# A graph network on one core: attention edges packed by step and stored as columns, with the output product moved to the attention node stage

## The chip, the core and the metric

The kernel runs on one core of one Trainium2 chip. A core has TensorE (PE, matmuls), VectorE (DVE), ScalarE (ACT), GpSimd (POOL) and SyncE (SP, which only issues transfers), and 16 DMA engines that move data between the chip's memory and the core. The metric is device time in microseconds of one execution, lower is better. Each engine runs its own list of instructions in order; semaphores hold one engine for another.

## The reference, cut to what matters

Four graph layers follow each other on 50,000 nodes of 128 features and 50,000 edges sorted by destination `dst`. The change is in the second one, a sparse attention:

```
K = (x @ Wk.T + bk);  V = (x @ Wv.T + bv);  Q = x              # 8 heads of 16
scores = sum(K[src] * Q[dst], -1) / 4
e = exp(scores - segment_max(scores, dst)[dst])
attn = e / (segment_sum(e, dst)[dst] + 1e-16)
out = segment_sum(V[src] * attn, dst)                           # one row for each node
h_attn = out @ Wo.T + bo
h = batchnorm(x + h_attn) ...
```

Because edges are sorted by `dst`, the edges of one node are a run of neighbours. The kernel keeps one sum for each run (`att_runs`), and the node stage spreads these sums to the nodes that have edges.

## The kernel before, in words

Edges and nodes are worked in 98 steps of 512 (four tiles of 128). `build` calls eleven stages one after the other, with a barrier of all engines between them. Two of them and some tables matter here.

**Attention edges** (`attention_edges`, instruction names e_..., 1344 to 2123 us). One loop over n is unrolled for every engine; at n each engine works on step n, n-1, ... of a long pipeline. Front half: POOL gathers 512 source rows (e_hs), ACT loads the destination rows (e_hd), PE turns both and makes K (e_k), DVE spreads the destination (e_hdt) and multiplies (e_kq), PE makes the scores of a group of 14 steps in one bank (e_s). Then come, once for each group, twelve short softmax steps on DVE, ACT and PE (e_x). Back half, from n = 30: PE makes V (e_v, L1518), DVE weights it (e_pv, L1342), DVE makes a 0/1 matrix `pick` of which run each edge belongs to (L1365, L1368), PE packs (e_p, L1528), DVE joins a run that crosses a border (`carry_step`, L1310 and L1312), ACT adds bv (e_att, L1419), PE multiplies with Wo (e_r, L1510), ACT copies out (e_packed, L1413), SP stores rows of runs (L1163). So n = 0 to 29 has the front half alone, n = 30 to 97 both, n = 98 to 133 the back half alone.

Packs are by half a step: edges 0 to 255 and 256 to 511 each have a pick 256 wide, a carry and a store of 256 rows of 512 bytes. Each store starts at the run where its half starts (a number read by `starts_of`) and waits for the store before it, since a store's unused rows are overwritten by the next.

There is one PSUM bank each for e_hs, e_hd, e_k, e_v, e_p and e_r. DVE's order within n is e_kq, e_hdt, e_pv, carry, the group's softmax step if any, pick. PE's order is e_s, e_hs, e_k, e_hd, e_r, e_v, e_p, e_x.

**Attention nodes** (`attention_nodes`, names n_..., 2124 to 2358 us). For each step SP and ACT load two blocks each of 128 run rows (n_runs), SP loads the step's node rows (n_h), PE turns these (L1660) and spreads the runs with a 0/1 matrix (n_t, L1668), ACT adds bo (n_own, L1688), DVE makes the matrix (L1630), the sum (n_tt, L1641) and statistics (L1648), ACT stores n_tt for 73 of the 98 steps; the other 25 stay in SBUF. Loads have four buffers, PSUM two banks for each use.

`prepare` makes the tables once: the run slot of each edge, which edges share the run at a border (`tail`), and whether a half continues a run (`halves`).

Of the kernel before, what the change touches and what calls it, by code (L numbers as in the profile page):

```python
# [16 lines left out]
P = 128  # L17
D = 128
# [356 lines left out]
def prepare(nc, size, a, scratch, out, k):  # L375

    S = size.steps
    with Phase(nc, "prep") as ph:
# [48 lines left out]
        halves = ph.sb("halves", [S, 2 * HALVES])  # L427
# [24 lines left out]
        def _(sp):  # L452
# [31 lines left out]
            sp.dma_start(scratch["halves"], halves[:, :]).then_inc(stored, 16)  # L484
# [71 lines left out]
        def _(dve):  # L556
# [75 lines left out]
            for h in range(HALVES):  # L632
                half = slice(h * HALF, (h + 1) * HALF)
                dve.tensor_scalar(run_slot[:, half], runs[:, half], runs[:, h * HALF:h * HALF + 1], 1.0, ALU.subtract,
                                  ALU.add)
                end = dve.tensor_scalar(tail[:, half], runs[:, half], runs[:, (h + 1) * HALF - 1:(h + 1) * HALF], None,
                                        ALU.is_equal)
            done(end)
            done(dve.tensor_scalar(halves[:, 0:HALVES], first[:, ::HALF], -1.0, 1.0, ALU.mult, ALU.add))
            dve.tensor_tensor(place_last[:, :], run_slot[:, :], last[:, :], ALU.mult)  # L640
            done(dve.tensor_tensor(halves[:, HALVES:2 * HALVES], halves[:, 0:HALVES], tail[:, ::HALF], ALU.mult))
# [425 lines left out]

def attention_edges(nc, size, a, scratch, k):
# [10 lines left out]
    with Phase(nc, "e1") as ph:  # L1079
        idx, idx_in = ph.sb("idx", [P, S, 2 * TILES], I32), ph.sem("idx_in")  # L1080
        half, half_in = ph.sb("half", [P, S, 2 * HALVES]), ph.sem("half_in")
# [10 lines left out]
        pick, pick_ready = ph.made("pick", [P, TILES, HALF])  # L1092
        att, att_ready = ph.made("att", [D, ROWS])
        packed, packed_ready = ph.made("packed", [P, TILES, D], 6)
# [4 lines left out]
        v_done, pack_done, out_done, carry_done = (ph.sem(n) for n in ("v_done", "pack_done", "out_done", "carry_done"))  # L1099
# [31 lines left out]
        ps_hs, ps_hd, ps_k, ps_v, ps_p, ps_r = (ph.ps(n) for n in ("hs", "hd", "k", "v", "p", "r"))  # L1131
# [18 lines left out]
        STEPS = S + 36  # L1150

        @block.sync
        def _(sp):
            sp.dma_start(idx[:, :, :], scratch["idx"].rearrange("p (s c) -> p s c", s=S)).then_inc(idx_in, 16)
            sp.dma_start(half[:, :, :].rearrange("p s c -> p (s c)"),
                         scratch["halves"].rearrange("s c -> (s c)").partition_broadcast(P)).then_inc(half_in, 16)
# [8 lines left out]
            sp.wait_ge(placed, HALVES * 16 * S)  # L1165
# [10 lines left out]
        def _(dve):  # L1176
# [21 lines left out]
            dve.wait_ge(half_in, 16)  # L1198
# [100 lines left out]
            def carry_step(j):  # L1299

                g, t = divmod(j, GROUP)
                dve.wait_ge(pack_done, j + 1)
                if t == 0 and g:
                    dve.wait_ge(factor_spread, g)
                    done(dve.tensor_copy(factor_col[:, :], ps_x[:, factor_at:factor_at + 1]))
                    done(dve.tensor_tensor(held[0][:, :], held[0][:, :], factor_col[:, :], ALU.mult))
                for h in range(HALVES):
                    own = flat(ps_p)[:, h * HALF:(h + 1) * HALF]
                    new = carry[(j * HALVES + h) % 3]
                    dve.scalar_tensor_tensor(new[:, :], held[0][:, :], half[:, j, HALVES + h:HALVES + h + 1],  # L1310
                                             own[:, HALF - 1:HALF], ALU.mult, ALU.add)
                    done(dve.scalar_tensor_tensor(own[:, 0:1], held[0][:, :], half[:, j, h:h + 1], own[:, 0:1],  # L1312
                                                  ALU.mult, ALU.add))
                    held[0] = new
                dve.sem_inc(carry_done, 1)

            for n in range(STEPS):
# [44 lines left out]
                if 0 <= j < S:  # L1362
                    dve.wait_ge(at(row_in, j), moved(j, j))
                    for t in range(TILES):
                        dve.tensor_scalar(at(pick, j)[:, t, 0:HALF - 1], k.place_row[:, 0:HALF - 1],  # L1365
                                          at(row, j)[:, RUN_SLOT * TILES + t:RUN_SLOT * TILES + t + 1].bitcast(F32), None,
                                          ALU.is_equal)
                    dve.tensor_copy(at(pick, j)[:, :, HALF - 1], values(at(row, j), TAIL)).then_inc(pick_ready, 1)  # L1368

        @block.scalar  # L1370
        def _(act):
# [12 lines left out]
            for n in range(STEPS):  # L1384
# [23 lines left out]
                j = n - 34  # L1408
                if 0 <= j < S:
                    act.wait_ge(out_done, j + 1)  # L1410
                    if j >= 6:
                        act.wait_ge(placed, (j - 5) * HALVES * 16)
                    act.activation(at(packed, j)[:, :, :], ps_r[:, :, :], ACT.Copy).then_inc(packed_ready, 1)  # L1413
                j = n - 32
                if 0 <= j < S:
                    act.wait_ge(carry_done, j + 1)
                    if j >= 2:
                        act.wait_ge(out_done, j - 1)
                    act.activation(at(att, j)[:, :], flat(ps_p), ACT.Identity, bias=k.bv[:, :]).then_inc(att_ready, 1)  # L1419
# [31 lines left out]
        def _(pe):  # L1451
# [22 lines left out]
            for n in range(STEPS):  # L1474
# [29 lines left out]
                j = n - 33  # L1504
                if 0 <= j < S:
                    pe.wait_ge(att_ready, j + 1)
                    if j:
                        pe.wait_ge(packed_ready, j)
                    for t in range(TILES):
                        ins = pe.matmul(ps_r[:, t, :], at(att, j)[:, t * P:(t + 1) * P], k.wo[:, :], start=True, stop=True)  # L1510
                    ins.then_inc(out_done, 1)
# [9 lines left out]
                if 0 <= j < S:  # L1521
# [4 lines left out]
                    for t in range(TILES):  # L1526
                        h = t // HALVES
                        ins = pe.matmul(flat(ps_p)[:, h * HALF:(h + 1) * HALF], at(pv, j)[:, t, :], at(pick, j)[:, t, :],  # L1528
                                        start=(t % HALVES == 0), stop=(t % HALVES == HALVES - 1))
# [64 lines left out]
def attention_nodes(nc, size, scratch, k, held):  # L1594

    S = size.steps
    with Phase(nc, "n1") as ph:
        h1, h1_in = ph.loaded("h1", [P, TILES, D])
        runs, low_in = ph.loaded("runs", [P, TILES, D])
        high_in = ph.dma_sems("high_in")  # L1600
# [4 lines left out]
        turned, spread_done, stats_done = ph.sem("turned"), ph.sem("spread_done"), ph.sem("stats_done")  # L1605
        ps_h, ps_t = ph.banks("h"), ph.banks("t")
# [3 lines left out]
        def _(sp):  # L1610
            def body(i, u):
                if live(i, S):
                    begins = starts_of(nc, k, i, HALVES, HALVES)
                    if begun(i - 4):
                        sp.wait_ge(spread_done, i - 3)
                    for t in range(HALVES):
                        sp.dma_start(at(runs, u)[:, t, :], scratch["att_runs"][bass.ds(begins[t], P), :]
                                     ).then_inc(at(low_in, u), 16)
                    if begun(i - 4):
                        sp.wait_ge(turned, i - 3)  # L1620
                    sp.dma_start(flat(at(h1, u)), rows_of(scratch["h1"], i)).then_inc(at(h1_in, u), 16)
            each_step(body, S, 0)
# [30 lines left out]
        def _(pe):  # L1653
            def body(i, u):
                if live(i, S):
                    pe.wait_ge(at(h1_in, u), moved(i, u))
# [5 lines left out]
                    pe.wait_ge(at(low_in, u), moved(i, u, HALVES))  # L1662
                    pe.wait_ge(at(high_in, u), moved(i, u, HALVES))
                    pe.wait_ge(pick_ready, i + 1)
                    if begun(i - 2):
                        pe.wait_ge(tt_ready, i - 1)
                    for t in range(TILES):
                        ins = pe.matmul(at(ps_t, u)[:, t, :], at(runs, u)[:, t, :], at(pick, u)[:, t, :], start=True,  # L1668
                                        stop=True)
                    ins.then_inc(spread_done, 1)  # L1670
            each_step(body, S, 0)

        @block.scalar
        def _(act):
            def body(i, u):
                if live(i, S):
                    begins = starts_of(nc, k, i, 2 * HALVES, HALVES, ACT_ENGINE)
                    if begun(i - 4):
                        act.wait_ge(spread_done, i - 3)
                    for t in range(HALVES):  # L1680
                        act.dma_start(at(runs, u)[:, HALVES + t, :], scratch["att_runs"][bass.ds(begins[t], P), :]
                                      ).then_inc(at(high_in, u), 16)
                j = i - 3
                if live(j, S):
                    act.wait_ge(turned, j + 1)
                    if begun(j - 2):
                        act.wait_ge(tt_ready, j - 1)
                    act.activation(at(own, u - 3)[:, :, :], at(ps_h, u - 3)[:, :, :], ACT.Identity, bias=k.bo[:, :]  # L1688
                                   ).then_inc(own_ready, 1)
                j = i - 5  # L1690
                if live(j, S) and not stays(j):
                    act.wait_ge(tt_ready, j + 1)
# [1047 lines left out]
```

## Time and profile before

| what | value |
|---|---|
| median of 3 runs | 5549.26 us (5548.88 to 5553.06) |
| profiled execution: span | 5553.0 us |
| the first of the three runs | 5553.06 us |
| attention edges, first DVE instruction to the next stage's | 1344.5 to 2123.8 us |
| attention nodes | 2123.8 to about 2358 us |
| busy over the span | PE 69%, DVE 70%, ACT 35%, POOL 55% |

The stages run in sequence, so a stage's own time counts, and what bounds it differs: the page's slices show PE at 9 tenths and DMA at 6 in the attention edges, and DMA at 9 tenths in the attention nodes. The engine that is busy all the time in a stage, or the chain that comes back to itself in each step, sets its time. The chain that ended last covers only the end of the program and tells nothing of these two stages.

### The profile page before, as it was taken

How to read it: one execution, taken by the hardware profiler on the slowest of the kernel's cores; microseconds unless marked ns; L12 is line 12 of the kernel's file. 1: busy time of each engine (PE TensorE's matmuls, PEld its weight loads, DVE VectorE, ACT ScalarE, POOL GpSimd, SP SyncE). 2: the span in 40 equal slices, each digit the busy share in tenths (PEclk: the TensorE clock that was granted, in tenths of full speed). 3: DMA queues.
4: the chain of work that ended last, by engine and by line, in shares of the span. 5: the costliest groups of instructions: out<-in, count | busy, mean ns of one | idle time of the engine just before them, and what ended most of it. 6: DMA issues, size and time to landing. Idle time of an engine off the chain costs nothing. (4 is left out here: it accounts for less than half of the span.)

```text
span 5553.0 us, 78447 instructions
## 1 busy us (share of the span) xinstructions
PE 3832.7 (69%) x16966; PEld 2540.9 (46%) x16966; DVE 3883.1 (70%) x12531; ACT 1958.3 (35%) x4351; POOL 3037.0 (55%) x2764
## 2 busy tenths in 40 slices
PE   2767744332799996699755578878566798888830
PEld 1545533332477775544455566667422343333310
DVE  4766658884588876756655556666498788888756
ACT  1555523332122222255555522222166333333310
POOL 3666627776776600000377768888700677777730
PEclk9998865555899999999877779898799899999965
DMA  8666657774666627966676667777599111111149
GB/s 291 141 140 145 144 143 234 219 214 149 177 184 180 182 57 228 303 206 210 213 224 213 214 141 131 130 129 132 95 346 321 37 32 37 40 42 44 45 159 366
DMA packets 912565, 921.62 MB, mean 166 GB/s; under 512 B 164711, under 2 KB 615031, under 8 KB 912111
## 3 DMA queue, kind: packets, MB, share of 16 engines
q1 hardware_dynamic: 528378, 525.51, 32.9%
q10 hardware_dynamic: 251957, 246.40, 13.1%
q0 software_dynamic: 131904, 146.31, 13.0%
q14 instruction: 237, 1.94, 0.1%
q8 instruction: 89, 1.46, 0.1%
HBM read 525.03 MB, written 426.96 MB: 171 GB/s over the span
## 5 line engine op out<-in xcount | busy, mean ns | idle before, releaser
L689 POOL DMA_INDIRECT at_first_table<-n_h,n_first_edge x784 | 803.0, 1024 | 1124.8 <-POOLq L688 937.5
L2582 PE MATMUL e_m<-e_by_rel,rel_w 128*128 128x512 f32 x1568 | 718.3, 613 | 0.0
L678 POOL DMA_INDIRECT e_xs<-x_table,e_idx x392 | 377.1, 962 | 421.1 <-POOLq L677 307.1
L678 POOL DMA_INDIRECT e_x<-x,e_idx x392 | 410.3, 1047 | 247.6 <-POOLq L677 176.9
L678 POOL DMA_INDIRECT e_hs<-h_table,e_idx x392 | 420.7, 1073 | 176.4 <-POOLq L677 92.0
L2496 DVE SCALAR_TENSOR_TENSOR e_by_rel<-e_y,e_part_t 128x512 f32<-128x512 f32 x784 | 476.2, 679 | 32.6 <-PE e_y L2597 25.5
L689 POOL DMA_INDIRECT rel_sum_table<-e_res,scat_placed x392 | 396.7, 1012 | 149.6 <-POOLq L677 71.4
L2582 PEld LDWEIGHTS e_m<-e_by_rel,rel_w 128*128 128x128 f32 x1568 | 302.8, 199 | 346.1 <-issue 346.1
L970 PE MATMUL n_m<-n_mean,n_pick 128*128 128x129 f32 x784 | 204.8, 442 | 343.4 <-DVE n_pick L1035 343.4
L268 ACT ACTIVATE e_norm_std<-e_norm_moments,eps 128x4 f32<-128x4 f32 x196 | 58.3, 297 | 977.9 <-DVE e_norm_moments L260 977.9
L292 ACT ACTIVATE n_h<-n_x,n_norm_shift,n_norm_rstd 128x128 f32<-128x128 f32 x684 | 280.8, 482 | 311.0 <-issue 245.1
L700 POOL DMA_INDIRECT sum_table<-e_res,e_target x196 | 305.1, 1557 | 94.7 <-issue 56.7
L700 POOL DMA_INDIRECT sum_high_table<-e_res,e_target x196 | 316.9, 1617 | 61.1 <-issue 46.6
L970 PEld LDWEIGHTS n_m<-n_mean,n_pick 128*128 128x128 f32 x784 | 175.5, 329 | 372.6 <-DVE n_pick L1035 372.6
L253 DVE BATCH_NORM_STATS2 e_norm_stats<-e_x 128x6 f32<-128x128 f32 x392 | 85.4, 280 | 226.6 <-DMA e_x<-x,e_idx 226.6
L2066 PE MATMUL n_v<-ident,n_vt 128*128 128x128 f32 x392 | 85.2, 356 | 193.7 <-ACT n_vt L2032 193.0
L2294 PE MATMUL e_p<-w_node,e_hdt 128*128 128x128 f32 x784 | 121.5, 303 | 133.3 <-DVE e_hdt L2230 133.2
L893 PE MATMUL e_c<-e_res,e_pick 128*128 128x130 f32 x392 | 92.9, 323 | 161.8 <-ACT e_packed L834 158.1
L2327 PE MATMUL e_s<-e_same,e_msg 128*128 128x256 f32 x784 | 204.2, 408 | 0.0
L2269 ACT ACTIVATE e_gate<-e_g 128x512 f32<-128x512 f32 x98 | 58.5, 597 | 390.0 <-PE e_g L2307 388.2
L268 ACT ACTIVATE n_norm_std<-n_norm_moments,eps 128x4 f32<-128x4 f32 x294 | 86.2, 293 | 308.6 <-DVE n_norm_moments L260 308.1
L1528 PE MATMUL e_p<-e_pick,e_pv 128*128 128x256 f32 x784 | 187.8, 383 | 8.8 <-ACT e_att L1419 8.1
(398 smaller groups left out, 10133.0 us busy)
## 6 DMA issues: line engine op xcount, KB each, us to landing
x_table<-n_x ACTq DMA_DIRECT2D x244, 256.0 KB
n_x<-x_table SPq DMA_DIRECT2D x244, 256.0 KB
mean_runs_table<-e_packed SPq DMA_DIRECT2D x196, 130.0 KB
n_mean<-mean_runs_table SPq DMA_DIRECT2D x392, 65.0 KB
at_first_table<-zero ACTq DMA_DIRECT2D x1, 25088.0 KB, 85.4
e_edge<-edge128T SPq DMA_DIRECT2D x98, 256.0 KB
e_keep<-col_tab_table SPq DMA_DIRECT2D x196, 128.0 KB
n_x<-x SPq DMA_DIRECT2D x98, 256.0 KB
```

The source lines that it names most:

```text
L268: act.activation(at(self.std, u)[:, :], at(self.moments, u)[:, :, 1], ACT.Sqrt, bias=k.eps[:, :]).then_inc(self.std_done, 1)
L292: last = act.activation(out[:, t, :], x[:, t, :], func, bias=at(self.shift, u)[:, t:t + 1], scale=at(self.rstd, u)[:, t:t + 1])
L678: pool.indirect_dma_start(out=tile[:, t, :], out_offset=None, in_=table, in_offset=bass.IndirectOffsetOnAxis(ap=idx[:, col + t:col + t + 1 ...
L689: pool.indirect_dma_start(out=table, out_offset=bass.IndirectOffsetOnAxis(ap=idx[:, t:t + 1], axis=0), in_=tile[:, t, :], in_offset=None, ...
L700: pool.indirect_dma_start(out=table, out_offset=bass.IndirectOffsetOnAxis(ap=idx[:, t:t + 1], axis=0), in_=tile[:, t, :], in_offset=None, ...
L893: pe.matmul(ps_c[b][:, 0, :], at(pick, u - 10)[:, b, 0:P], at(res, u - 10)[:, low, :], start=True, stop=False)
L970: ins = pe.matmul(at(ps_m, u - 1)[t // HALVES][:, t % HALVES, :], at(pick, u - 1)[:, t, :], at(mean, u - 1)[:, t, 0:D + 1], start=True, st ...
L1528: ins = pe.matmul(flat(ps_p)[:, h * HALF:(h + 1) * HALF], at(pv, j)[:, t, :], at(pick, j)[:, t, :], start=(t % HALVES == 0), stop=(t % HAL ...
L2294: ins = pe.matmul(ps_p[:, t, :], at(hdt, u - 1)[:, t, :], k.w_node[:, :], start=True, stop=True)
L2327: ins = pe.matmul(flat(at(ps_s, u))[:, half], at(msg, u)[:, t, :], at(same, u - 2)[:, t, :], start=(t % 2 == 0), stop=(t % 2 == 1))
L2496: ins = dve.scalar_tensor_tensor(at(by_rel, u - 5)[:, r, :], flat(ps_y), float(r), at(part_t, u - 5)[:, :], ALU.is_equal, ALU.mult)
L2582: ins = pe.matmul(flat(at(ps_m, u - 6)), k.rel_w[:, r, :], at(by_rel, u - 6)[:, r, :], start=(r == 0), stop=(r == RELS - 1))
```

## The change

In the edge stage packs are by whole step: `pick` is up to 512 wide (tile t can only reach runs 0 to 128(t+1), so its matrix has 129, 257, 385 or 512 columns), column 0 of the pack holds the sum of the run that ends the step and the other columns the runs. There is one carry and one store for each step. The product with Wo, its PSUM bank and the copy e_packed are gone from this stage, whose loop is three n shorter; ACT's e_att (now two instructions, 511 columns and one) is stored directly, as a block of 512 columns of a table that is now [128, runs]. The block begins at the run's number, so at any multiple of 4 bytes.

In the node stage SP loads for each step four blocks of 128 columns (128 pieces of 512 bytes, one from each of 128 table rows that lie 202,752 bytes apart). PE makes the product with Wo there (n_r), ACT copies it out (n_rows), and the spreading matmul of step i-1 follows. Loads of n_h and stores of n_tt move to POOL, ACT issues no transfer any more.

```diff
+def wide_of(t):
+    return min(P * (t + 1) + 1, ROWS)
...
-        packed, packed_ready = ph.made("packed", [P, TILES, D], 6)
+        att, att_ready = ph.made("att", [D, ROWS], 6)
...
-                begins = starts_of(nc, k, w, 0, HALVES)
-                sp.wait_ge(packed_ready, w + 1)
-                for h in range(HALVES):
-                    if w or h:
-                        sp.wait_ge(placed, (w * HALVES + h) * 16)
-                    sp.dma_start(run_rows(scratch["att_runs"], begins[h], HALVES),
-                                 at(packed, w)[:, HALVES * h:HALVES * h + HALVES, :]).then_inc(placed, 16)
+                begin = starts_of(nc, k, w, 0, 1)[0]
+                sp.wait_ge(att_ready, w + 1)
+                if w:
+                    sp.wait_ge(placed, w * 16)
+                sp.dma_start(scratch["att_runs"][:, bass.ds(begin, ROWS)], at(att, w)[:, :]).then_inc(placed, 16)
...
-                for h in range(HALVES):
-                    own = flat(ps_p)[:, h * HALF:(h + 1) * HALF]
-                    new = carry[(j * HALVES + h) % 3]
...
+                new = carry[j % 3]
+                dve.scalar_tensor_tensor(new[:, :], held[0][:, :], goes_on[:, j, 1:2], ps_p[:, 0:1], ALU.mult, ALU.add)
+                done(dve.scalar_tensor_tensor(ps_p[:, 1:2], held[0][:, :], goes_on[:, j, 0:1], ps_p[:, 1:2],
...
-                        dve.tensor_scalar(at(pick, j)[:, t, 0:HALF - 1], k.place_row[:, 0:HALF - 1],
+                        wide = wide_of(t)
+                        dve.tensor_scalar(at(pick, j)[:, t, 1:wide], k.place_row[:, 0:wide - 1],
...
-                    act.activation(at(packed, j)[:, :, :], ps_r[:, :, :], ACT.Copy).then_inc(packed_ready, 1)
...
-                    act.activation(at(att, j)[:, :], flat(ps_p), ACT.Identity, bias=k.bv[:, :]).then_inc(att_ready, 1)
+                    act.activation(at(att, j)[:, 0:ROWS - 1], ps_p[:, 1:ROWS], ACT.Identity, bias=k.bv[:, :])
+                    act.activation(at(att, j)[:, ROWS - 1:ROWS], ps_p[:, 0:1], ACT.Identity, bias=k.bv[:, :]
+                                   ).then_inc(att_ready, 1)
...
-                        ins = pe.matmul(ps_r[:, t, :], at(att, j)[:, t * P:(t + 1) * P], k.wo[:, :], start=True, stop=True)
-                    ins.then_inc(out_done, 1)
...
+                    for t in reversed(range(TILES)):
+                        wide = wide_of(t)
+                        ins = pe.matmul(ps_p[:, 0:wide], at(pv, j)[:, t, :], at(pick, j)[:, t, 0:wide],
+                                        start=(t == TILES - 1), stop=(t == 0))
...
 def attention_nodes
         @block.sync
+                begins = starts_of(nc, k, i, HALVES, TILES)
+                if begun(i - 4):
+                    sp.wait_ge(product_done, i - 3)
+                for t in range(TILES):
+                    sp.dma_start(at(runs, u)[:, t, :], scratch["att_runs"][:, bass.ds(begins[t], P)]
+                                 ).then_inc(at(runs_in, u), 16)
...
+        @block.gpsimd
+                if live(i, S):
+                    if begun(i - 4):
+                        pool.wait_ge(turned, i - 3)
+                    pool.dma_start(flat(at(h1, u)), rows_of(scratch["h1"], i)).then_inc(at(h1_in, u), 16)
+                j = i - 7
+                if live(j, S) and not stays(j):
+                    pool.wait_ge(tt_ready, j + 1)
+                    pool.dma_start(cols_of(scratch["tt"], j), flat(at(tt, u - 7))).then_inc(at(tt_out, u - 7), 16)
...
+                    for t in range(TILES):
+                        ins = pe.matmul(at(ps_r, u)[:, t, :], at(runs, u)[:, t, :], k.wo[:, :], start=True, stop=True)
+                    ins.then_inc(product_done, 1)
...
+                    act.activation(at(rows, i)[:, :, :], at(ps_r, i)[:, :, :], ACT.Copy).then_inc(rows_ready, 1)
...
-    scratch["att_runs"] = table("att_runs", (R + ROWS, D))
+    scratch["att_runs"] = table("att_runs", (D, R + ROWS))
```

`prepare` makes the run slots and `tail` once for 512 columns and a table `goes_on` of two columns in place of `halves` of four.

PE in the attention edges, one n of the middle, as it stood before:

```order
L1481 MATMUL e_s<-e_kq,e_head_win 112x512
L1489 MATMUL e_hs<-ident,e_hs 128x128 x4
L1496 MATMUL e_k<-e_hst,wk 128x512
L1502 MATMUL e_hd<-ident,e_hd 128x128 x4
L1510 MATMUL e_r<-wo,e_att 128x128 x4
L1518 MATMUL e_v<-wv,e_hst 128x128 x4
L1528 MATMUL e_p<-e_pick,e_pv 128x256 x4
```

and as it stands now:

```order
L1477 MATMUL e_s<-e_kq,e_head_win 112x512
L1485 MATMUL e_hs<-ident,e_hs 128x128 x4
L1492 MATMUL e_k<-e_hst,wk 128x512
L1498 MATMUL e_hd<-ident,e_hd 128x128 x4
L1506 MATMUL e_v<-wv,e_hst 128x128 x4
L1516 MATMUL e_p<-e_pick,e_pv 128x512
L1516 MATMUL e_p<-e_pick,e_pv 128x385
L1516 MATMUL e_p<-e_pick,e_pv 128x257
L1516 MATMUL e_p<-e_pick,e_pv 128x129
```

e_r left the stage, and the four packs of 256 columns became four of 512, 385, 257 and 129.

SP in the attention nodes, one step before (TENSOR_LOAD reads the starts, ISA is an address, DMA an issue):

```order
L180 TENSOR_LOAD starts
L1617 ISA
L1617 DMA n_runs<-att_runs_table 128x128
L1617 ISA
L1617 DMA n_runs<-att_runs_table 128x128
L1621 DMA n_h<-h_table 128x512
```

and now:

```order
L180 TENSOR_LOAD starts
L1605 REGISTER_ALU
L1605 DMA n_runs<-att_runs_table 128x128
L1605 REGISTER_ALU
L1605 DMA n_runs<-att_runs_table 128x128
L1605 REGISTER_ALU
L1605 DMA n_runs<-att_runs_table 128x128
L1605 REGISTER_ALU
L1605 DMA n_runs<-att_runs_table 128x128
```

The two loads that ACT issued have come to SP, and n_h has gone to POOL.

## Rows read from the trace of the kernel before

**Rows 1.** Windows: length, busy us (instructions) by engine, clock, DMA share, GB/s.
```profile
1600.00:1940.00 340.00, 335.69 (x1976) 254.53 (x1975) 298.38 (x776) 99.96 (x173) 227.34 (x200) 1.00 0.63 181
...
2150.00:2340.00 190.00, 128.07 (x991) 113.64 (x992) 153.76 (x247) 56.35 (x82) 0.00 (x0) 0.99 0.97 312
```

**Rows 2.** Timeline, attention edges, PE in the middle: start, duration, engine, instruction.
```profile
1705.15 1.02 PE L1481 MATMUL e_s<-e_kq,e_head_win 128*112 128x512 f32 x2
...
1707.74 1.06 PE L1510 MATMUL e_r<-wo,e_att 128*128 128x128 f32 x8
...
1708.63 1.06 PE L1518 MATMUL e_v<-wv,e_hst 128*128 128x128 f32 x8
...
1709.53 1.89 PE L1528 MATMUL e_p<-e_pick,e_pv 128*128 128x256 f32 x8
...
1711.26 1.02 PE L1481 MATMUL e_s<-e_kq,e_head_win 128*112 128x512 f32 x2
```

**Rows 3.** Timeline, same stage: e_pv on DVE at the same place of two groups.
```profile
1677.41 0.69 DVE L1342 TENSOR_TENSOR e_pv<-e_v,e_weight_t 128x512 f32<-128x512 f32 x1 [0.72 <-PE e_p L1528]
...
1687.82 0.66 DVE L1342 TENSOR_TENSOR e_pv<-e_v,e_weight_t 128x512 f32<-128x512 f32 x1
...
1770.54 0.69 DVE L1342 TENSOR_TENSOR e_pv<-e_v,e_weight_t 128x512 f32<-128x512 f32 x1 [0.72 <-PE e_p L1528]
```

**Rows 4.** Timeline, same stage's tail: the chain from one pack to the next.
```profile
2057.42 1.97 PE L1528 MATMUL e_p<-e_pick,e_pv 128*128 128x256 f32 x8 [0.68 <-ACT e_att L1419]
...
2059.52 0.69 DVE L1342 TENSOR_TENSOR e_pv<-e_v,e_weight_t 128x512 f32<-128x512 f32 x1 [1.66 <-PE e_p L1528]
2060.13 0.21 DVE L1310 SCALAR_TENSOR_TENSOR e_carry<-e_carry,e_half,e_p 128x1 f32<-128x1 f32 x1
...
2060.51 0.21 DVE L1310 SCALAR_TENSOR_TENSOR e_carry<-e_carry,e_half,e_p 128x1 f32<-128x1 f32 x1
...
2060.95 0.69 ACT L1419 ACTIVATE e_att<-e_p,bv 128x512 f32<-128x512 f32 x1 [3.18 <-DVEq L1315]
...
2061.78 1.97 PE L1528 MATMUL e_p<-e_pick,e_pv 128*128 128x256 f32 x8 [0.29 <-ACT e_att L1419]
```

**Rows 5.** Groups by form, whole span: busy us, mean ns of one, idle before.
```profile
L1365 DVE TENSOR_SCALAR e_pick<-place_row,e_row 128x255 f32<-128x255 f32 x392 | 111.3, 344 | 4.5
...
L803 DVE TENSOR_SCALAR e_pick<-place_row,e_row 128x256 f32<-128x256 f32 x196 | 71.0, 362 | 0.0
L803 DVE TENSOR_SCALAR e_pick<-place_row,e_row 128x128 f32<-128x128 f32 x196 | 65.1, 332 | 5.3 <-DMA e_row<-row_tab_table 4.9 <-PE e_c L897 0.4
...
L1869 DVE TENSOR_SCALAR ff_counts<-ff_counts,ff_carry 98x512 f32<-98x512 f32 x8 | 3.8, 470 | 0.0
```

**Rows 6.** The same view, ACT: an operation on four columns.
```profile
L268 ACT ACTIVATE n_norm_std<-n_norm_moments,eps 128x4 f32<-128x4 f32 x294 | 86.2, 293 | 308.6 <-DVE n_norm_moments L260 308.1 <-issue 0.3
```

**Rows 7.** Timeline, the end of attention edges and the start of attention nodes.
```profile
2091.49 29.55 SPq L1163 DMA_DIRECT2D att_runs_table<-e_packed  x15
...
2109.01 1.97 PE L1528 MATMUL e_p<-e_pick,e_pv 128*128 128x256 f32 x8 [0.81 <-ACT e_att L1419]
...
2123.78 2.50 DVE L1630 TENSOR_TENSOR n_pick<-place_row,local 128x512 f32<-128x512 f32 x4 [12.04 <-PEq L235]
```

**Rows 8.** DMA queues, 2150 to 2340 us: SP's, packets, MB, share of 16 engines.
```profile
q1 hardware_dynamic: 35363, 32.19, 53.6%
```

**Rows 9.** SP's DMA queue, 5350 to 5540 us, pieces of 2 KB alone.
```profile
q1 hardware_dynamic: 23644, 43.07, 61.6%
```

**Rows 10.** SP's DMA queue, 800 to 1300 us (mean nodes).
```profile
q1 hardware_dynamic: 66022, 48.73, 39.6%
```

**Rows 11.** Waits, 2150 to 2340 us: engine, line, released by, us in total, times, longest.
```profile
PE n_h L1660 <- DMA n_h<-h_table: 60.5, 69, 2.8
```

**Rows 12.** Timeline, 772 to 800 us: SP issues four loads of run rows for each step.
```profile
777.87 4.38 SPq L937 DMA_DIRECT2D n_mean<-mean_runs_table  x8
...
783.79 1.88 SPq L937 DMA_DIRECT2D n_mean<-mean_runs_table  x4
```

**Rows 13.** Groups by form, whole span: transfers that POOL issues.
```profile
L689 POOL DMA_INDIRECT at_first_table<-n_h,n_first_edge x784 | 803.0, 1024 | 1124.8 <-POOLq L688 937.5 <-issue 170.8 <-DVE n_first_edge L1021 11.0
```

More of the change, by code:

```diff
@@ L633, in _ @@
                 half = slice(h * HALF, (h + 1) * HALF)
[L634 to L641, printed above, removed]
+                end = dve.tensor_scalar(place_last[:, half], runs[:, half], runs[:, h * HALF:h * HALF + 1], 1.0,
+                                        ALU.subtract, ALU.add)
+            dve.tensor_scalar(tail[:, :], runs[:, :], runs[:, ROWS - 1:ROWS], None, ALU.is_equal)
+            dve.tensor_scalar(goes_on[:, 0:1], first[:, 0:1], -1.0, 1.0, ALU.mult, ALU.add)
+            done(dve.tensor_scalar(run_slot[:, :], runs[:, :], runs[:, 0:1], 1.0, ALU.subtract, ALU.add))
+            dve.tensor_tensor(place_last[:, :], place_last[:, :], last[:, :], ALU.mult)
+            done(dve.tensor_tensor(goes_on[:, 1:2], goes_on[:, 0:1], tail[:, 0:1], ALU.mult))
             done(dve.tensor_scalar(inv_deg[:, :], inv_deg[:, :], carry[:, 1, RELS:RELS + 1], None, ALU.max))
@@ L1611, in body, with _ @@
             def body(i, u):
+                begins = starts_of(nc, k, i, HALVES, TILES)
[4 more added lines that the diff above has]
+                                 ).then_inc(at(runs_in, u), 16)
+            each_step(body, S, 0)
+        @block.gpsimd
+        def _(pool):
+            def body(i, u):
                 if live(i, S):
-                    begins = starts_of(nc, k, i, HALVES, HALVES)
                     if begun(i - 4):
[L1615 to L1622, printed above, removed]
+                        pool.wait_ge(turned, i - 3)
[4 more added lines that the diff above has]
+                    pool.dma_start(cols_of(scratch["tt"], j), flat(at(tt, u - 7))).then_inc(at(tt_out, u - 7), 16)
+            each_step(body, S, 7)
+            for u in range(SLOTS):
+                if not stays(u):
+                    pool.wait_ge(tt_out[u], all_moved(S, u))
         @block.vector
@@ L1661, in body @@
                     ins.then_inc(turned, 1)
[L1662 to L1666, printed above, removed]
+                j = i - 1
+                if live(j, S):
+                    pe.wait_ge(rows_ready, j + 1)
+                    pe.wait_ge(pick_ready, j + 1)
+                    if begun(j - 2):
+                        pe.wait_ge(tt_ready, j - 1)
                     for t in range(TILES):
-                        ins = pe.matmul(at(ps_t, u)[:, t, :], at(runs, u)[:, t, :], at(pick, u)[:, t, :], start=True,
+                        ins = pe.matmul(at(ps_t, j)[:, t, :], at(rows, j)[:, t, :], at(pick, j)[:, t, :], start=True,
                                         stop=True)
                     ins.then_inc(spread_done, 1)
-            each_step(body, S, 0)
+            each_step(body, S, 1)
         @block.scalar
@@ L1676, in body @@
                 if live(i, S):
[L1677 to L1688, printed above, removed]
-                                   ).then_inc(own_ready, 1)
-                j = i - 5
-                if live(j, S) and not stays(j):
-                    act.wait_ge(tt_ready, j + 1)
-                    act.dma_start(cols_of(scratch["tt"], j), flat(at(tt, u - 5))).then_inc(at(tt_out, u - 5), 16)
-            each_step(body, S, 5)
-            for u in range(SLOTS):
-                if not stays(u):
-                    act.wait_ge(tt_out[u], all_moved(S, u))
+                    act.wait_ge(product_done, i + 1)
+                    if begun(i - 2):
+                        act.wait_ge(spread_done, i - 1)
+                    act.activation(at(rows, i)[:, :, :], at(ps_r, i)[:, :, :], ACT.Copy).then_inc(rows_ready, 1)
+                    act.wait_ge(turned, i + 1)
+                    if begun(i - 2):
+                        act.wait_ge(tt_ready, i - 1)
+                    act.activation(at(own, i)[:, :, :], at(ps_h, i)[:, :, :], ACT.Identity, bias=k.bo[:, :]
+                                   ).then_inc(own_ready, 1)
+            each_step(body, S, 0)
 class BatchNorm:
```

66 lines of the change are left out of this document (26 added, 40 removed).

## The prediction

> **What bounds it now.** I read the slices of the page first, to see that the two stages of the change differ, then windows over each. In the attention edges' middle PE is busy 335.7 of 340 us at full clock, DVE 88%, DMA 63%; in the attention nodes DMA is at 0.97 and 312 GB/s, PE at 67%, DVE at 81% [rows 1]. So the reader is to see a stage set by PE and a stage set by transfers; in the second PE waits for n_h 60.5 us of 190 [rows 11]. The timeline comes next, since it gives PE's price for each part of a step: from e_s to e_s 6.11 us, of which e_r has 0.89 (to the start of e_v) and e_p 1.73 (to the next e_s) [rows 2]. Fourteen steps take 93.13 us rather than 14 x 6.11 = 85.5: the other 7.6 are the softmax matmuls and waits for DVE, which paces the one step that takes 10.41 [rows 3]. In the tail no front half covers the back half, and the period, 4.36 us, is a closed chain: e_p, e_pv, two carries, e_att, next e_p [rows 4].
>
> **Edges, the middle (n = 30 to 97, 68 steps).** Removed from PE: e_r, 0.89. Added: e_p has 512+385+257+129 = 1283 columns for 1024; 1.73 x 1283/1024 = 2.17, so +0.44. Net -0.45 a step, -30.6 us if PE stays the bound. DVE: the second carry goes, 0.38 (from carry to carry, rows 4); pick changes from four of 0.344 (1.38) to 128, 256, 384 and 511 columns, 0.33+0.36+0.42+0.47 = 1.58, the third taken between its neighbours [rows 5]. So DVE sheds 0.18 a step where PE sheds 0.45. In the step that DVE paces, and the one that catches up behind it, PE's gain is mostly lost; I give back 0.8 us a group, 4 us for five groups. Left: -27. ACT loses e_packed and gets a second, one-column e_att: it isn't the bound, and its issues of loads follow e_att as before. SP's two chained stores become one; a store takes 1.97 us in the tail [rows 7], and twice that would still be inside a step of 5.7, so it is hidden.
>
> **Edges, the tail (about 27 steps on that chain).** e_p +0.44, carry -0.38, and the second e_att stands between the packs. The trace has no one-column e_att. It can't cost less than nothing nor more than the 0.29 us of the smallest ACT operation that the rows show [rows 6]; as two in a row overlap in part I take half, 0.15. Period 4.57, +0.21 x 27 = +6 us. PE's e_r, which vanishes here too, was not on the chain.
>
> **Edges, the end.** Before: from the last e_p to the next stage's first instruction 14.77 us; SP's fifteen stores take 29.55 us, so the last issue ends at 2121.04, 2.74 before the next stage [rows 7]. Now e_p 2.41, 0.13 to DVE, 0.44 for one carry, 0.98 for e_att, one store of 256 KB, and then 1.1 (2.74 and the issue's 0.37, less a store's 1.97). The store lies between 1.97 and 3.94, one and two of today's; I take 2.6, nearer to one, since the number of pieces falls from 512 to 128. Sum 7.7: -7 us. Stage: -27 + 6 - 7 = -28, with bounds -15 (DVE takes all but 0.18 a step: 12 for 27) and -35 (nothing given back, no cost of the second e_att).
>
> **Nodes.** A step is 190/82 = 2.32 us (82 n_own on ACT, rows 1) and holds 2.32 x 0.97 x 16 = 36 us of DMA engine time. Bytes and pieces stay: 512 of 512 bytes, 128 of 2 KB for n_h, 128 for n_tt in three of four steps. Changed is where the 512-byte pieces begin. Prices: SP's queue with 2 KB pieces alone has 61.6% of 190 x 16 us for 43.07 MB, 89 ns each [rows 9]. In the attention nodes SP moves one third of its bytes in run rows; 53.6% is 1629 us, less 10,480 x 89 ns leaves 696 us for 20,960 pieces: 33.2 ns each [rows 8]. The only pieces here that don't begin at a multiple of 512 bytes and are read in bulk are mean nodes' rows of 520: 39.6% of 8000 us is 3168, less 11,806 x 89 ns, leaves 2117 us for 47,215: 44.8 ns [rows 10]. At that price a step has 512 x 11.6 ns = 5.9 us more, 0.37 over 16 engines: 2.69, and +36 us over 98 steps. Lower bound of the added cost nothing (alignment free), upper twice, 0.74. I take the row's own.
>
> The Trainium skill (DMA: Bandwidth & Descriptors, How a descriptor splits into AXI transactions) speaks against this change: a piece that doesn't start on a 256-byte boundary also fetches what lies between that boundary and its start. By it a 512-byte piece goes from 16 beats of 32 bytes to about 20 on average, an estimate of 33.2 x 1.25 = 41.5 ns, 0.27 us a step, and a total near no change; the rows of 520 bytes agree in sign and are dearer.
>
> SP's issue comes into reach: mean nodes issue four loads and their starts in the same way, 4.38 us for two steps of which 2 x 1.88 are issues, so 0.62 for starts and 2.50 a step [rows 12]. It is below 2.69 and hidden, but is a floor. PE gains a product of 0.89 a step (as e_r) on 128.07/82 = 1.56 busy: about 2.45, hidden too, with little room. POOL gets 1.75 issues a step; its nearest row is an indirect transfer of 128 pieces at 1.02 us [rows 13], so 1.8 us, hidden; bounds nothing and 1.3 with the gap between two. One more product and copy before the first output and a later store at the end: +2. Stage: +38.
>
> **Sum.** -28 + 38 = +10 us against the profiled execution's own 5553.0 (nothing of note lies around it: the first run has 5553.06). That run is 3.8 above the median of 5549.26; the difference carries over: 5559. `prepare` swaps a few operations of under half a microsecond: nothing.
>
> **Rivals.** (B) Alignment is free and SP's issue is the floor: 2.50 a step, +18 + 2 in the nodes, -8 in all: 5541. For it: the 520-byte row doesn't tell an odd start from an odd length. Against: its price, a third above the aligned one.
> (C) Slower: the store of n_tt now closes a loop. POOL issues it for step j only behind the n_h load of j+7, which waits until j+4 is turned; DVE's sum of j+4 needs that buffer, n_own of j+6 needs the sum, the turn of j+8 needs n_own. Two issues at 1.3, the store's time, 0.7 each for sum and copy and 0.4 for the turn make 4.4 plus the store, for four steps. It decides when a store takes over 4 x 2.69 - 4.4 = 6.4 us. Unloaded it is 2 [rows 7]; behind two loads in its queue, 768 KB at half of 312 GB/s, 4.9 + 2 = 6.9. With 7.6 the step is 3.0: +67 + 2 - 28 = +41: 5590. For it: DMA share near 1 and one POOL queue for both. Against: today's store, with five steps' lag on ACT, hardly shows.
> (D) DVE takes the edges over: 0.18 a step for 0.45 gives -12 in place of -27, +25 in all: 5574. For it 88% and the group's long step; against, PE's 99%.
> (E) Alignment free and column loads issued faster than 2.32 a step: nodes +2, in all -26: 5523.
> That the change does not do what it says is excluded by the order, where e_r is gone from the stage.
>
> **How the numbers follow.** Chances: forecast 0.40, B 0.28, C 0.17, D 0.08, E 0.07. The forecast's own range is 5549 to 5569. The range runs from B's low side, short of E, to just past C: 5530 to 5594. No change is what a measurement of this kernel can't tell from it, 0.2% or 11 us (5538 to 5560). Slower by more: C, D and 0.15 of the forecast, 0.40. Faster by more: E, 0.13 of B and 0.03 of the forecast, 0.23. The rest, 0.37, within.
>
> **What would show it.** In the profile after, e_pv at equal places of two groups 87.5 to 88.5 us apart (93.13 now); tail period near 4.6; the next stage some 7 us closer to the last e_p. In the nodes: 2.69 a step with DMA at 0.95 or more and SP's pieces near 45 ns confirms the step that carries the sign; DMA below 0.9 with SP issuing without a gap is B; DVE's n_tt waiting for the DMA of tt_table is C. A 14-step distance above 90 is D. The forecast is wrong if the node stage gains or loses more than 15 us against 272.

## Result, and the profile after

The changed kernel takes 5588.4 us (median of 4 runs, 5578.59 to 5593.22) against 5549.07 us (4 runs, 5545.89 to 5553.06): ratio 1.007, 95% interval 1.0056 to 1.0084, so slower by 0.7%. Ratios are of fast runs alone; one of e1's ten, at 7993.7 us, is not among them. The forecast was 5559, range 5530 to 5594. Its sum came out too low by 29 us, and the step that failed is the one that carried the sign, what sets the node stage. By stages of the two profiled executions (first DVE instruction to the next stage's first):

| stretch | before, us | after, us | difference | forecast |
|---|---|---|---|---|
| up to attention edges | 1344.5 | 1349.9 | +5.4 | 0 |
| attention edges | 779.3 | 743.9 | -35.4 | -28 |
| attention nodes | 234.1 | 305.0 | +70.9 | +38 |
| all behind them | 3195.1 | 3192.5 | -2.6 | 0 |
| span | 5553.0 | 5591.4 | +38.4 | +10 |

The first line tells nothing of the change: in e2, e4, e7 and e8, whose code up to there is that of after, the edges begin at 1334.8, 1329.2, 1350.9 and 1361.0. Code that stays the same also bounds what can be read from one stage: the edges of after take 739.9 to 745.6 us in the runs that keep them (e1 to e6 and e9 to e12), its nodes 301.6 and 300.9 in e7 and e8.

The windows of after, in the columns of [rows 1]; the first is the edges' middle, the second the nodes:

```profile
1600.00:1940.00 340.00, 335.97 (x1676) 222.55 (x1675) 308.19 (x718) 87.87 (x184) 230.95 (x205) 1.00 0.62 191
2150.00:2340.00 190.00, 154.39 (x1278) 146.86 (x1279) 120.49 (x192) 75.03 (x128) 59.55 (x112) 0.99 0.86 245
```

The edges are still PE's (336 of 340 us). The nodes are no longer anyone's on this view: PE 81%, DVE 63%, DMA fallen from 0.97 to 0.86. Either an engine that the view doesn't count is full, or a chain of waits sets the step. The waits of the same stretch (us in total, times, longest) say for what the rest waits:

```profile
POOL n_h L1615 <- PE n_h L1667: 127.9, 63, 3.4
ACT n_rows L1688 <- PE n_r L1661: 115.1, 64, 3.3
DVE n_tt L1642 <- PE n_t L1676: 50.7, 45, 3.4
PEld n_r L1661 <- DMA n_runs<-att_runs_table: 43.2, 40, 2.2
PE n_r L1661 <- DMA n_runs<-att_runs_table: 35.7, 36, 2.0
```

POOL, ACT and DVE wait for PE, and PE for the run columns, in 36 to 40 of 64 steps. DVE's wait for the store of n_tt, rival C's sign, is 2.1 us in all. Who is late with the run columns stands in SP's list. First its issues over the whole node stage and its reads of starts from 2130 to 2339 us (count, duration in ns as min/median/max, first and last start), then two reads of neighbouring steps:

```profile
L1605 SPq DMA_DIRECT2D n_runs<-att_runs_table x392: 332/333/1454, 2094.8 to 2382.8; - x196
...
L180 SPq TENSOR_LOAD <-starts x71: 298/867/1744, 2130.5 to 2338.6; - x71
...
L180 SPq TENSOR_LOAD <-starts x1: 304/304/304, 2165.6 to 2165.6; - x1
...
L180 SPq TENSOR_LOAD <-starts x1: 867/867/867, 2167.9 to 2167.9; - x1
```

From the first of the 392 issues to the last are 288 us, 2.95 us a step. Step by step in the trace, four issues with their register instructions take 1.99 us from the first start to the last end, and 0.96 passes to the next step's first issue, of which the read of starts is 0.75 (mean). SP reaches a step's first issue 5.8 us (median) behind the start of the product that frees its buffers, so it doesn't wait for a buffer: it is simply busy. Both kinds of read stood in the kernel before already, in SP's list of mean nodes, from which the forecast took its price:

```profile
L180 SPq TENSOR_LOAD <-starts x1: 310/310/310, 779.9 to 779.9; - x1
...
L180 SPq TENSOR_LOAD <-starts x1: 863/863/863, 782.8 to 782.8; - x1
```

The queues of [rows 8] in after:

```profile
q0 software_dynamic: 8971, 29.38, 48.2%
q1 hardware_dynamic: 36986, 16.85, 37.3%
```

37.3% of 190 x 16 us is 1134 us for 16.85 MB / 512 = 32,910 pieces: 34.5 ns, not 44.8.

At the stage's end DVE waits 6.66 us behind its last statistics for the next stage, 1.09 before. POOL's last store of n_tt, issued at 2390.31, has moved its bytes by 2392.3; what the other engines then wait for is POOL, which stands in one instruction of the barrier (DRAIN, L232) for 5.29 us:

```profile
2093.84 2.50 DVE L1631 TENSOR_TENSOR n_pick<-place_row,local 128x512 f32<-128x512 f32 x4 [4.46 <-PEq L235]
...
2390.31 0.54 POOL L1619 DMA_DIRECT2D tt_table<-n_tt  x1 [1.69 <-DVE n_tt L1642]
...
2398.88 2.81 DVE L1707 BATCH_NORM_AGGREGATE ff_bn_mv<-bn_stats 128x2 f32<-128x588 f32 x1 [6.66 <-PEq L235]
```

```profile
L232 POOLq DRAIN  x1: 5290/5290/5290, 2392.8 to 2392.8; - x1
```

It takes 5.29 us in each run in which POOL issues this stage's transfers, and does not hold the barrier in the kernel before or in e5, e6 and e9, where POOL issues none there (DVE's wait is 0.83 to 1.09 us in these). Why it takes so long isn't shown.

The edges: e_pv at the places of [rows 3], and a tail step as in [rows 4]:

```profile
1684.10 0.66 DVE L1341 TENSOR_TENSOR e_pv<-e_v,e_weight_t 128x512 f32<-128x512 f32 x1
...
1771.62 0.66 DVE L1341 TENSOR_TENSOR e_pv<-e_v,e_weight_t 128x512 f32<-128x512 f32 x1
...
2035.44 2.40 PE L1516 MATMUL e_p<-e_pick,e_pv 128*128 128x512 f32 x8
...
2039.02 0.69 ACT L1413 ACTIVATE e_att<-e_p,bv 128x511 f32<-128x511 f32 x1 [3.72 <-DVEq L1314]
2039.60 0.26 ACT L1414 ACTIVATE e_att<-e_p,bv 128x1 f32<-128x1 f32 x1
...
2040.00 2.40 PE L1516 MATMUL e_p<-e_pick,e_pv 128*128 128x512 f32 x8
```

Fourteen steps take 87.5 us (93.1 before), a tail step 4.56 (4.36 before).

### The profile page after: what moved, and what is told of

Read it like the earlier page. It is cut to its first block and busy times, and to the rows that moved or that the text cites. A ratio compares the mean times of both kernels' runs of the same rounds, so it can differ in the third digit from the quotient of the medians.

```text
span 5591.4 us, 77858 instructions
## 1 busy us (share of the span) xinstructions
PE 3873.5 (69%) x16966; PEld 2538.5 (45%) x16966; DVE 3862.3 (69%) x12335; ACT 1974.1 (35%) x4449; POOL 3120.7 (56%) x2935
## 5 line engine op out<-in xcount | busy, mean ns | idle before, releaser
L2493 DVE SCALAR_TENSOR_TENSOR e_by_rel<-e_y,e_part_t 128x512 f32<-128x512 f32 x784 | 476.3, 680 | 35.4 <-PE e_y L2594 28.5
L699 POOL DMA_INDIRECT sum_table<-e_res,e_target x196 | 305.0, 1556 | 94.7 <-issue 57.9
L1615 POOL DMA_DIRECT2D n_h<-h_table x98 | 52.7, 538 | 374.3 <-PE n_h L1667 192.9
L1516 PE MATMUL e_p<-e_pick,e_pv 128*128 128x257 f32 (+3 forms) x784 | 232.1, 439 | 5.8 <-ACT e_att L1414 4.5
L1815 PE MATMUL ff_m<-ff_hb,ff 128*128 128x512 f32 x392 | 186.1, 598 | 16.9 <-ACT ff_hb L1794 16.9
```

Source lines behind the costliest of these rows:

```text
L699: pool.indirect_dma_start(out=table, out_offset=bass.IndirectOffsetOnAxis(ap=idx[:, t:t + 1], axis=0), in_=tile[:, t, :], in_offset=None, ...
L1516: ins = pe.matmul(ps_p[:, 0:wide], at(pv, j)[:, t, :], at(pick, j)[:, t, 0:wide], start=(t == TILES - 1), stop=(t == 0))
L1815: ins = pe.matmul(flat(at(ps_m[n], u)), k.ff1[:, n, :], flat(at(hb, u)), start=True, stop=True)
L2493: ins = dve.scalar_tensor_tensor(at(by_rel, u - 5)[:, r, :], flat(ps_y), float(r), at(part_t, u - 5)[:, :], ALU.is_equal, ALU.mult)
```

## Experiments

The theory after this profile: SP's own list of instructions sets the node stage. Its rivals: unaligned pieces (the forecast), POOL's queue, and a start held in a register that makes the transfer itself slow. Different executions of the kernel before ran from 5532 to 5577 us in these sessions, so runs are compared by stage.

| run | node stage, us | SP's step, us | SP behind the buffer's product, us | PE busy | DMA |
|---|---|---|---|---|---|
| changed kernel | 305.0 | 2.95 | 5.8 | 0.81 | 0.86 |
| e1 starts padded | 275.7 | 2.64 | 4.1 | 0.90 | 0.94 |
| e2 split 3 + 1 | 269.9 | 2.60 | 4.1 | 0.91 | 0.95 |
| e3 fixed, aligned | 237.7 | 2.24 | 1.3 | 1.00 | 1.00 |
| e4 fixed, unaligned | 234.6 | 2.22 | 1.2 | 1.00 | 1.03 |
| e5 padded, ACT's queue | 263.1 | 2.59 | 4.7 | 0.90 | 0.93 |
| e6 ACT's queue alone | 303.0 | 3.00 | 6.8 | 0.82 | 0.83 |
| e9 as e5, starts rounded | 266.0 | 2.61 | 4.5 | 0.89 | 0.89 |
| e10 fixed, distinct, aligned | 234.8 | 2.21 | 1.1 | 1.00 | 1.00 |
| e11 fixed, distinct, unaligned | 238.2 | 2.25 | 1.1 | 1.00 | 1.02 |
| e12 padded, split 3 + 1 | 245.4 | 2.32 | 2.4 | 0.97 | 0.99 |

The last two columns are the windows' shares from 2150 us to 2340 (changed kernel), 2270 (e3, e4) and 2310 (others). The fourth is the median from the start of PE's product of step i-4 to SP's first issue of step i; some 1.1 us is the least, the product itself.

**e1, starts padded.**

```diff
-        starts_tab = ph.sb("starts_tab", [S, HALVES + TILES], I32)
+        starts_tab = ph.sb("starts_tab", [S, 2 * TILES], I32)
...
-                begins = starts_of(nc, k, i, HALVES, TILES)
+                begins = starts_of(nc, k, i, TILES, TILES)
```

> The table of starts gets rows of 8 words in place of 6, so that the four starts of a node step begin at a multiple of 16 bytes in each step; all else is as in the changed kernel. Theory (SP's own list of instructions sets the node stage: four issues and one read of starts, 2.95 us a step, and the read takes 0.30 us in odd steps and 0.87 or more in even ones because the four words straddle a 16-byte border there): reads fall to 0.30, SP's step to 2.5, the node stage from 305 to about 262 us, the total to 5546. If the read alternates for another reason: stage 305, total 5588. Rival (pieces that begin anywhere cost DMA time, as forecast): stage 305, total 5588.

Ratio to the kernel before 1.0013 (1.0002 to 1.0024). SP's reads:

```profile
L180 SPq TENSOR_LOAD <-starts x74: 293/303/1059, 2131.7 to 2325.5; - x74
```

The alternation is gone, the stage falls by 29 us with bytes, pieces and queues unchanged. So the read counts on the path, and the rival (no change, since the pieces stay unaligned) falls. The stage missed the expected 262: 2.64 a step for 2.5, as reads average 0.41. The mean nodes read the padded table too, and their stage hardly moves: 562.5 us for 565.7.

**e2, one load of four issued by ACT.**

```diff
-                for t in range(TILES):
+                for t in range(3):
                     sp.dma_start(at(runs, u)[:, t, :], ...
...
+                        act.dma_start(at(runs, u)[:, 3 + t, :], scratch["att_runs"][:, bass.ds(begins[t], P)]
```

> In the node stage ACT issues one of the four loads of run columns, three steps ahead of its own work, and SP three; table of starts as in the changed kernel. Theory (SP's list is the bound): SP's step falls by one issue of 0.50 to 2.45, and PE's work (2.4) or DMA (41 us of engine time over 16 engines, 2.55) is the bound: node stage about 262 us, total 5546. Rival (pieces that begin anywhere cost DMA time): bytes and pieces are the same, stage 305, total 5588.

Ratio 0.9997 (0.9986 to 1.0009). One issue less shortens the stage by 35 us. SP's step is 2.60 and not 2.45: a read of three words never has the short form.

```profile
L180 SPq TENSOR_LOAD <-starts x77: 662/679/1624, 2129.7 to 2328.7; - x77
```

Why some reads take up to 1.6 us (1.7 in the changed kernel) stays open.

**e3 and e4, fixed columns.**

```diff
-                begins = starts_of(nc, k, i, HALVES, TILES)
...
+                    begin = (i * 240 + t * 60) // P * P + 0        # e4: + 37
```

> The node stage's loads begin at fixed columns, all multiples of 128 (512 bytes), so there is no read of starts and every piece is aligned; the columns are not those that the nodes need, so the output is not the reference's. Theory (SP's list is the bound, alignment costs nothing): SP's step about 1.8, hidden; DMA or PE sets 2.5 a step, node stage about 260. Rival (alignment costs 0.37 us a step): also about 260, but then the next run, which is unaligned, is 36 us longer.

> As the run before, but every load begins 37 columns (148 bytes) behind a multiple of 128. Theory (alignment costs nothing): node stage within 6 us of the aligned one, pieces of 512 bytes near 34 ns in both. Rival (forecast's step): 44.8 ns for 33.2, 0.37 us a step, stage 36 us longer than the aligned one; by an estimate of 41.5 ns (the Trainium skill, DMA: Bandwidth & Descriptors, How a descriptor splits into AXI transactions) 26 us longer.

**e10 and e11**, the same with `begin = (i * TILES + t) % 214 * P + 0` and `+ 37`, since in e3 and e4 neighbouring loads often read one block.

> As e3 (fixed columns, all aligned, no read of starts), but the loads walk through the table block by block, so that no block is read again within 53 steps, where e3 often read one block twice in a row; the output is not the reference's. Theory A (alignment): node stage 238 as in e3. Theory B (register or read): 238. Theory C (different data cost more than the same again): 250 to 262.

> As e10, 37 columns (148 bytes) further on: unaligned, and no block read again. Theory A (alignment costs where the neighbouring bytes were not read just before): node stage 260 or more, 20 us above e10. Theory B: 235 as in e4. Theory C: as e10, within 6 us.

Four runs between 234.6 and 238.2 us: unaligned is 3.1 shorter in one pair, 3.4 longer in the other, which is within the 4 us by which the same nodes differ in three runs, and data that repeat or don't make no difference. Theory and rival had both put e3 near 260; it is 22 shorter, since neither PE nor DMA needs the 2.5 us a step that both took. Alignment is seen only in DMA's own time. SP's queue, 2150 to 2310 us, in e10 and then in e11:

```profile
q1 hardware_dynamic: 41004, 18.68, 41.6%
```

```profile
q1 hardware_dynamic: 40936, 18.65, 45.1%
```

Over 2560 us of engine time and 36,480 and 36,430 pieces that is 29.2 and 31.7 ns: 2.5 ns or 9% more, which 16 engines have for 0.08 us a step. It is hidden, for without reads of starts PE is full, here in e10:

```profile
2150.00:2310.00 160.00, 159.38 (x1434) 159.18 (x1433) 132.49 (x216) 88.77 (x144) 67.30 (x126) 1.00 1.00 324
```

72 steps in 160 us, 2.22 a step: PE's floor, where the forecast had 2.45. DMA's share reads 1.00 there and 1.02 in e11 as well, but PE waits for no run columns in e10 and for 1.2 us of them in e11. These runs don't tell a start from a register from the time of its read; e12 does.

**e5 and e6, n_h and n_tt issued by ACT**, with padded starts and without.

```diff
+                    act.dma_start(flat(at(h1, u)), rows_of(scratch["h1"], i)).then_inc(at(h1_in, u), 16)
...
-                    pool.dma_start(flat(at(h1, u)), rows_of(scratch["h1"], i)).then_inc(at(h1_in, u), 16)
```

> Starts in rows of 8 words as in e1, and ACT issues the loads of n_h and the stores of n_tt in place of POOL, three steps ahead and five behind. Theory (with SP's reads cheap, e1's 2.63 us a step is DMA time, 39.5 us of engine time, and pieces of 2 KB in POOL's queue cost 100 ns for the 89 of rows 9; the stage's end waits 6.7 us for POOL's last store): pieces fall to about 89 ns, 37 us of engine time, step 2.4 (PE's work is 2.35), end 1 us: node stage 240 to 250 us, total 5515 to 5522. Rival (POOL's queue costs nothing of its own; the DMA time is that of the real pieces): step stays at 2.6, stage about 262, total 5538.

> ACT issues n_h and n_tt as in e5, but starts stay in rows of 6 words. Theory (SP's list with its reads of 0.30 and 0.87 us is the bound): step 2.85 to 2.95, node stage about 295, 5 us of the gain from the end of the stage. Rival (the changed kernel's node stage is slow because POOL's queue is): stage about 250 as in e5.

e6 is the changed kernel's stage again, 303.0 (295 expected), so POOL's queue isn't the cause. e5's theory fell: its step is near e1's (2.59 for 2.64), its 2 KB pieces take 97 ns and not 89; ratio to the kernel before 0.9992 (0.9983 to 1.0001). What it gains on e1 is 12.6 us, about half of it at the stage's end, where POOL's DRAIN no longer holds the barrier:

```profile
2359.82 2.81 DVE L1704 BATCH_NORM_AGGREGATE ff_bn_mv<-bn_stats 128x2 f32<-128x588 f32 x1 [0.84 <-PEq L235]
```

**e9, e5 with starts rounded down to aligned ones.**

```diff
+            done(dve.tensor_scalar(starts_tab[:, TILES:2 * TILES], starts_tab[:, TILES:2 * TILES], 7, 7,
+                                   ALU.logical_shift_right, ALU.logical_shift_left))
```

> As e5, but each start of the node stage's loads is rounded down to a multiple of 128 columns (512 bytes), so that all pieces are aligned and loads next to each other often read the same block; the output is not the reference's. In e5 DMA is at 0.93 with 39 us of engine time a step, 2.6 us. Theory A (real starts cost DMA time for their alignment): engine time falls to 35 to 36 us, step 2.35, node stage about 240. Theory B (a start taken from a register, or its read, costs the time, wherever it points): stage 263 as in e5. Theory C (it is the number of different table rows' parts that counts, and rounding makes some of them the same): between, 245 to 258.

266.0: theory B's number. SP's pieces fall from 32.8 ns (40.1% of 2560 us for 16.01 MB) to 29.4 (35.9% for 16.02), much as between e11 and e10. DMA's share falls to 0.89 and the stage gets no shorter, so DMA was not its bound in e5 either.

**e7, four matmuls put back into the edges; e8, one e_att.**

```diff
+                if 0 <= n - 33 < S:
+                    for t in range(TILES):
+                        pe.matmul(ps_r[:, t, :], k.wo[:, :], k.wo[:, :], start=True, stop=True)
```

```diff
-                    act.activation(at(att, j)[:, 0:ROWS - 1], ps_p[:, 1:ROWS], ACT.Identity, bias=k.bv[:, :])
-                    act.activation(at(att, j)[:, ROWS - 1:ROWS], ps_p[:, 0:1], ACT.Identity, bias=k.bv[:, :]
+                    act.activation(at(att, j)[:, :], ps_p[:, :], ACT.Identity, bias=k.bv[:, :]).then_inc(att_ready, 1)
```

> The changed kernel with four extra matmuls of 128 columns in PE's list of attention edges, where e_r stood, into a PSUM bank of their own that nobody reads and that wait for nothing. Theory (PE bounds the middle and e_r was off the chain in the tail): 0.89 us more in each of some 65 middle steps less what the group's long step hides, e_pv 14 steps apart 97 to 100 us for 87.5; the tail's period unchanged at 4.56; stage 50 to 60 us longer than 744, total 5640. Rival (the gain of the middle came from the shorter chain through carry and e_att, not from PE's list): stage longer by under 20 us.

> The changed kernel with one ACT instruction of 512 columns for e_att in place of 511 and one, so the columns of the stored block stand one place off and the output is not the reference's. Theory: the second instruction costs 0.15 us in each tail step where the chain e_p, e_pv, carry, e_att closes, so the tail's period falls from 4.56 to 4.4, and nothing in the middle: stage 2 to 4 us shorter. Rival (it is hidden behind the first): period 4.56.

e7: stage 795.3, 51.4 longer, tail period 4.56 still, and fourteen steps 98.4:

```profile
1702.04 0.67 DVE L1342 TENSOR_TENSOR e_pv<-e_v,e_weight_t 128x512 f32<-128x512 f32 x1
...
1800.42 0.67 DVE L1342 TENSOR_TENSOR e_pv<-e_v,e_weight_t 128x512 f32<-128x512 f32 x1
```

PE's list sets the middle and e_r was not on the tail's chain. e8: tail period 4.41, so the second e_att costs the 0.15 that was taken, 2.0 us over the last thirteen steps (58.0 for 60.0). The stage is 1.8 us shorter, less than the runs with unchanged edges differ among themselves, so the period tells it and the stage doesn't.

**e12, padded starts, SP reads four and issues three, ACT the last.** e1's table and e2's split, and

```diff
-                begins = starts_of(nc, k, i, HALVES, 3)
+                begins = starts_of(nc, k, i, TILES, TILES)
```

> Starts in rows of 8 words; SP reads all four words (0.30 us) and issues three of the four loads, ACT reads the fourth start (0.28 us) and issues the last load three steps ahead; n_h and n_tt on POOL as in the changed kernel. Theory (SP's list of issues and reads is the bound in each version so far, at 2.95, 2.64, 2.60 and 2.59 us a step, and PE's work of 2.22 stands next): SP's list falls to 1.5 + 0.5 = 2.0, PE sets 2.25 to 2.35 a step, node stage 238 to 248 us, total 25 to 35 us below the kernel before. Rival (a start from a register makes the DMA itself slower, 39 us of engine time a step): step 2.6, stage 265 to 270, total as before.

5537.54 us against 5570.13 in the same session: ratio 0.9944 (0.9932 to 0.9956), faster than the kernel before, and so than the changed one with its 1.007. By the profiles the edges take 744.9 us for 779.3 and the nodes 245.4 for 234.1, which is 23 of the 33 us; where the rest lies isn't shown. The window and the waits, 2150 to 2310 us:

```profile
2150.00:2310.00 160.00, 155.43 (x1368) 154.10 (x1368) 126.72 (x206) 83.27 (x137) 64.48 (x121) 0.99 0.99 309
```

```profile
POOL n_h L1617 <- PE n_h L1670: 94.7, 68, 3.4
...
PEld n_r L1664 <- DMA n_runs<-att_runs_table: 5.9, 7, 2.1
```

PE waits 5.9 us for run columns, in 7 of 69 steps, and is busy 97%. Starts still come from registers and point where the nodes need them, and 309 GB/s go through: a start in a register doesn't slow the transfer. What it costs is its read on the issuing engine's list: four issues take about as long with fixed columns (2.06 us in e10) as with starts from registers (1.99 in the changed kernel).

## Why the prediction was right and wrong

- **Edges, middle: -27.** From the first e_pv to the 73rd the trace gives 471.8 us before, 440.5 after: -31.3. The 14-step distance came out as named (87.5). The step was right, and e7 shows its cause; the 4 us given back to DVE were too many. (The bounds for the whole stage, -15 and -35, are -13 and -36 by the forecast's own terms.)
- **Edges, tail: +6.** The period was right (4.57 forecast, 4.56 measured), the count wrong: 27 steps were put on that chain, but from the 73rd e_pv to the last the stage grew by only 0.6 us. The first twelve of these steps together became 2.4 shorter, and the chain's 0.2 a step shows only in the last thirteen (+3.0). Why the first twelve gain isn't shown.
- **Edges, end: -7.** From the last e_p to the next stage are 7.25 us, where the forecast had 7.7.
- **Nodes, alignment: +36, the step that failed.** It took the price of rows of 520 bytes [rows 10] for the price of any odd start. Measured are 34.5 ns for 44.8 in the changed kernel, and 2.5 ns for the forecast's 11.6 between e10 and e11. By the forecast's own sign (the node stage within 15 us of 272) it was wrong: the stage took 305. The Trainium skill (DMA: Bandwidth & Descriptors, How a descriptor splits into AXI transactions), from which the forecast drew 25% as an estimate, has the sign right: e11 shows 9%, in DMA time that nothing waits for.
- **Nodes, SP's floor: 2.50 and hidden.** It is 2.95 and the bound. Rival B named the mechanism, but with 2.50 it gave 5541, the wrong side. [Rows 12] hold one gap between two steps, 0.62 by the forecast's working, and the read in that gap was one of the short kind, 0.31; the next in the same trace takes 0.86. In the node stage the gap is 0.96, of it 0.75 for the read, and four issues take 1.99 for 1.88. Both kinds in turn would make about 2.8 (an estimate: 1.99, 0.21 beside the read, and the mean of 0.30 and 0.87); the rest is longer reads, whose cause stays open. 2.95 in place of 2.69 over 98 steps is 25 us, and with it the forecast's own sum is 5584, near the 5588 measured: the mis-sized floor is nearly the whole miss, though smaller ones of either sign cancel beside it. The sign given beforehand (DMA below 0.9, SP without a gap) did show. The Trainium skill (Perfetto Trace Analysis, DMA Optimizations) says that balancing transfers over the engines that can issue them may help where descriptor generation, and not the moving of data, is the bottleneck. e2 agrees, with 35 us of the stage, though SP's list holds reads of starts beside its issues.
- **Nodes, end: +2.** POOL's DRAIN alone adds 5.6 us to DVE's wait, a term that the forecast didn't have; e5 and e6, where ACT issues the transfers, show it.
- **PE 2.45 a step, hidden.** It was hidden, and e10 puts its floor at 2.22. So e12 loses only 11 us in the nodes and keeps the 34 that the edges gain.
- **Rivals.** C and E didn't occur, nor D: e_pv's distance of 87.5 and e7 exclude it. C's price is doubtful by itself: its 7.6 has no working, and with its own 6.9 the step is 2.83 and the total 5573. Its sign does show in e12, where DVE waits 24.1 us for stores of n_tt, but PE, busy 97%, sets the step there. That the total fell into the range owes something to chance: the edges gained 7 more than forecast, the nodes lost 33 more.

## What to carry to other kernels

Count the issuing engine's list as a resource of its own: each load of this kind is some 0.5 us, each read of starts 0.3 to 0.9 and at times up to 1.7, and no busy column of the windows shows it. When loads move from two engines to one, add that list up for every step, from an average over many steps, before pricing bytes. A share of DMA that falls while PE waits for loads points to the issuer; experiments that shorten its list, as e1 and e2 do, decide it.

## What the runs showed of the hardware

A read of starts costs by its words: one word 0.28 us (SP in the edges after), two 0.48 (nodes before), three 0.68 (e2), four 0.87 where they straddle a multiple of 16 bytes, but four that begin at one 0.30 (e1). The Trainium skill (Runtime: NRT & Kernel Launch, Instruction fetch mechanics) gives some 200 ns for each register of such a load, speaking of registers that are filled from the chip's memory. Here the words lie in the core's own memory, and the first four cases agree with it: each further word adds 0.19 to 0.20 us. The fast case of four aligned words does not follow it. One word (edges after) and two (nodes before) by their rows:

```profile
L180 SPq TENSOR_LOAD <-starts x97: 272/279/542, 1528.9 to 2087.0; - x97
```

```profile
L180 SPq TENSOR_LOAD <-starts x91: 462/478/1461, 2129.8 to 2337.7; - x91
```
